# Down projection in half chunks over two PSUM banks, and one more unit whose heads VectorE sums

### Which function is being tuned?

```
xn = layernorm(x)
scores = einsum('bhqd,bhkd->bhqk', Q, K) * scale        # Q, K, V from xn
attn = softmax(scores, axis=1)                          # over the 16 heads
context = einsum('bhqk,bhkd->bhqd', attn, V)
for e in range(8):                                      # top 2 of 8 experts
    y = mlp(xn, expert_gate_w[e], expert_up_w[e], expert_down_w[e])
    out = out + where(sel[:, None], y * wmean, 0)
out = out + mlp(xn, shared_gate_w, shared_up_w, shared_down_w)
return x + context @ Wo.T + bo + out
```

### Which lines change?

The down projection goes in eight halves of ten products. Halves 0, 2 and 4 are written to bank 6 (that of Z and its reciprocals), the others to bank 7 (that of the context). Six halves are drained one by one, half a chunk each, and the last chunk whole. The drains stand at other places in VectorE's order: half 0 before the maximum of the second unit, halves 1 to 4 behind the maximum in the first four steps, half 5 behind the first product, the last chunk behind the third. TensorE's waits for drains follow, and the last twenty products are spread over two steps as 12 and 8. `BY_VECTOR` goes from 4 to 5: the heads of the fifth unit are summed by VectorE, behind its first product and the drain of half 5, and GpSimd's L591 and TensorE's `z_sum` begin with the sixth.

```diff
-        BY_VECTOR = 4
+        BY_VECTOR = 5
...
-        DOWN_BANK, DOWN_ORDER = 7, (2, 3, 0, 1)
+        DOWN_ORDER, DOWN_HALVES = (2, 3, 0, 1), 6
+        def down_bank(half):
+            return bank[6 if half in (0, 2, 4) else 7]
...
-                    act.wait_ge(s_dn, 1 if u == 2 else 2)
+                    act.wait_ge(s_dn, 2 if u == 2 else 4)
...
-            def add_mlp(c, count):
-                dve.wait_ge(s_dn, count)
-                rows = x_sb[:, 4 * c:4 * c + 4, :].rearrange("p t d -> p (t d)")
-                dve.tensor_tensor(rows, rows, bank[DOWN_BANK], ALU.add).then_inc(s_base, 1)
+            def add_mlp(i):
+                dve.wait_ge(s_dn, i + 1)
+                t0, t1 = (2 * (i % 2), 2 * (i % 2) + 2) if i < DOWN_HALVES else (0, 4)
+                c = DOWN_ORDER[i // 2]
+                rows = x_sb[:, 4 * c + t0:4 * c + t1, :].rearrange("p t d -> p (t d)")
+                dve.tensor_tensor(rows, rows, down_bank(i)[:, P * t0:P * t1], ALU.add).then_inc(s_base, 1)
...
                 u = u0 + j
+                front = isinstance(u, int) and u < 4
+                if isinstance(u, int) and u == 0:
+                    dve.wait_ge(s_xbo, 1)
+                    add_mlp(0)
                 if exists(u + 1):
                     max_over_heads(u + 1, (j + 1) % 2)
+                if front:
+                    add_mlp(u + 1)
                 if exists(u - LAG) and not (isinstance(u, int) and u - LAG >= LAST):
                     probabilities(u - LAG, j - LAG)
-                if isinstance(u, int) and u < CTX_LAG and u % 2 == 0:
-                    if u == 0:
-                        dve.wait_ge(s_xbo, 1)
-                    add_mlp(DOWN_ORDER[u // 2], u // 2 + 1)
+                if isinstance(u, int) and not front and u in (4, 6):
+                    add_mlp(u + 1 if u == 4 else DOWN_HALVES)
                 if by_vector(u):
                     z_of_first(u)
...
-                    if m % (4 * HT) == 0:
-                        wait(pe, s_base, m // (4 * HT))
-                    ins = pe.matmul(bank[DOWN_BANK][:, P * t:P * t + P], hid_of(c, p)[:, P * t:P * t + P],
+                    half, first, last = m // (2 * HT), m % (2 * HT) == 0, m % (2 * HT) == 2 * HT - 1
+                    if first and half >= 2 and half <= DOWN_HALVES:
+                        pe.wait_ge(s_base, half - 1 if half < DOWN_HALVES else DOWN_HALVES)
+                    ins = pe.matmul(down_bank(half)[:, P * t:P * t + P], hid_of(c, p)[:, P * t:P * t + P],
                                     down_sb[:, p, :], start=(p == 0), stop=(p == HT - 1))
-                    if m % (4 * HT) == 4 * HT - 1:
+                    if last and half != DOWN_HALVES:
                         ins.then_inc(s_dn, 1)
...
-                        pe.wait_ge(s_base, 4)
+                        pe.wait_ge(s_base, DOWN_HALVES + 1)
...
-                       (60, 70, 70), (71, 75, 80)]
+                       (60, 72, 72), (72, 72, 80)]
```

### What did one profiled run look like?

How to read it: one execution, slowest core, us unless ns; L and a number is a source line. 1 busy time by engine, 2 the same in 40 slices (tenths; PEclk the granted TensorE clock), 3 DMA queues, 4 the chain that set the end, 5 groups by cost and what they waited for, 6 DMA issues and landing times.

```text
span 1215.0 us, 38976 instructions
## 1 busy us (share of the span) xinstructions
PE 1202.3 (99%) x15747; PEld 783.1 (64%) x15747; DVE 1182.1 (97%) x676; ACT 866.0 (71%) x1978; POOL 1132.5 (93%) x813
## 2 busy tenths in 40 slices
PE   8999999999999999999999999999999999999998
PEld 4377666666666666666666666666666666666666
DVE  7689999999999999999999999999999999999998
ACT  6456777777777777777777677777777777777774
POOL 4548999999999999999999999999999999999997
PEclk9999999999999999999999999999999999999999
DMA  2510010001011100100010110010011101000000
GB/s 86 126 59 20 29 37 35 21 35 37 30 65 39 44 21 37 37 28 27 37 71 35 38 37 28 27 37 37 27 49 56 38 29 37 37 25 31 37 28 19
DMA packets 32996, 47.73 MB, mean 39 GB/s; under 512 B 14385, under 2 KB 18609, under 8 KB 32945
## 3 DMA queue, kind: packets, MB, share of 16 engines
q1 hardware_dynamic: 32944, 47.01, 11.1%
HBM read 26.03 MB, written 4.19 MB: 25 GB/s over the span
## 4 chain that ended last, share of the span: by engine, by line
PE 95%; DVE 2%; ACT 2%; issue 0%; DMA 0%; POOL 0%; DVEq 0%; ACTq 0%
PE context_bank L1250 26%; PE scores L1192 23%; PE normalizers L1268 22%; PE scores L1222 18%; PE scores L1148 1%; PE scores L1163 1%; PE context_bank L1096 1%; DVE mx L933 1%; ACT ex L742 0%; ACT ex L745 0%; PE scores L1276 0%; DVE stats L808 0%; DMA x_sb<-x 0%; PE context_bank L1284 0%; PE scores L1057 0%
## 5 line engine op out<-in xcount | busy, mean ns | idle before, releaser
L583 POOL TENSOR_TENSOR xnT<-ex 128x1024 f32<-128x1024 f32 x255 | 601.5, 2359 | 40.3 <-ACT ex L748 37.4
L933 DVE TENSOR_REDUCE mx<-scores 128x128 bf16<-128x2048 f32 x256 | 584.0, 2281 | 2.8 <-PE scores L1192 2.6
L941 DVE TENSOR_TENSOR ex<-ex,normalizers 128x2048 f32<-128x2048 f32 x250 | 568.6, 2275 | 1.9 <-ACT normalizers L699 1.8
L1250 PE MATMUL context_bank<-ex,v_st 128*32 128x128 f32 x8192 | 377.0, 281 | 0.1
L591 POOL TENSOR_TENSOR w_sb<-xnT 128x512 f32<-128x512 f32 x251 | 321.0, 1279 | 19.7
L1192 PE MATMUL scores<-q_st,k_st 72*128 72x128 bf16 x4096 | 326.0, 221 | 2.2 <-ACT ex L742 0.9
L1192 PEld LDWEIGHTS scores<-q_st,k_st 72*128 72x128 bf16 x4096 | 231.5, 97 | 111.7 <-issue 89.3
L1268 PE MATMUL normalizers<-w_sb,ident 128*128 128x128 f32 x2000 | 289.0, 287 | 0.0
L1250 PEld LDWEIGHTS context_bank<-ex,v_st 128*32 128x32 f32 x8192 | 178.6, 108 | 160.1 <-issue 105.2
L1268 PEld LDWEIGHTS normalizers<-w_sb,ident 128*128 128x128 f32 x2000 | 242.0, 191 | 48.4 <-issue 48.2
L1222 PE MATMUL scores<-mx,neg_ident 128*128 128x512 bf16 x1024 | 265.1, 381 | 1.3 <-DVE mx L933 1.2
(11 more groups left out here) (149 smaller groups left out, 313.3 us busy)
## 6 DMA issues: line engine op xcount, KB each, us to landing
k_st<-k_parts SPq DMA_DIRECT2D x64, 288.0 KB
v_st<-v_pad SPq DMA_DIRECT2D x64, 256.0 KB, 2.3
q_st<-q_parts SPq DMA_DIRECT2D x48, 96.0 KB
k_parts<-ex SPq DMA_DIRECT2D x12, 128.0 KB, 2.0
q_parts<-ex SPq DMA_DIRECT2D x12, 128.0 KB, 2.0
x_sb<-x SPq DMA_DIRECT2D x4, 256.0 KB, 3.7
out<-hid SPq DMA_DIRECT2D x3, 256.0 KB, 2.4
w_sb<-w SPq DMA_DIRECT2D x1, 640.0 KB, 4.3
```

The lines of the kernel that those rows point to most:

```text
L583: pool.tensor_tensor(sum2[:, j % 2, :], e[:, 0:1024], e[:, 1024:2048], ALU.add).then_inc(s_pair, 1)
L933: dve.tensor_reduce(mx[:, par, :], all_heads(par), AX.X, ALU.max).then_inc(s_m, 1)
L941: dve.tensor_tensor(e, e, r, ALU.mult).then_inc(s_p, 1)
L1250: ins = pe.matmul(ps_c[32 * jj:32 * jj + 32, P * s:P * s + P], v_st[:, (k // QS) % 2, h, :], ex[:, k % EBUF, P * h:P * h + P], start=False ...
```

### What were the times without the change?

| what | value |
|---|---|
| median of three runs | 1217.05 us (1217.02 to 1217.05) |
| profiled execution, its own time | 1217.0 us |
| its span | 1215.0 us |
| busy: PE (TensorE) | 1202.3 us, 99% |
| busy: DVE (VectorE) | 1182.1 us, 97% |
| busy: POOL (GpSimd) | 1132.5 us, 93% |
| busy: ACT (ScalarE) | 866.0 us, 71% |
| chain that ended last: PE | 95% |
| L933, maximum, DVE | x256, mean 2281 ns |
| L941, product, DVE | x250, mean 2275 ns |
| L583, 16 heads to 8, POOL | x255, mean 2359 ns |
| L591, 8 heads to 4, POOL | x251, mean 1279 ns |
| L557 and L564, reciprocal of a pair, POOL | x126 each, means 733 and 734 ns |
| L1096, down projection, PE | two passes per product, 160 in all, 64.4 to 100.5 us |

### Did it help?

Run time stayed within half a per cent, up by 0.34%.

The changed kernel takes 1221.33 us (median of seven runs, 1220.22 to 1222.38), the kernel before 1217.05 us (1216.89 to 1217.12): 1.0034 times as long, with a 95% interval of 1.0025 to 1.0044.

The account below looks back on a forecast made before the run. VectorE was taken to be busy until TensorE, which bounds the rest, waits for its maximum: a 4.9 us delay less 1.8 us of absorbed idleness leaves about 3.1 us. Forecast 1220.2 us, range 1216.8 to 1221.3 us.

Parts of the forecast that it names:

- The halves in two banks change little.: Down projection in the first seven units: splitting it into halves over two banks changes little by itself; no total given.
- TensorE's wait for the drain: TensorE's only wait for a drain, 0.83 us at 91.96 us, behind VectorE's first product: about 0.3 us shorter.
- The additions wait for GpSimd's instructions, each for one.: VectorE's three additions for the fifth unit (0.69, 0.42, 0.29 us): each loses one GpSimd instruction (2.35, 1.28, 0.73 us).
- The maximum that began at 91.82 us moves by some 4.9 us.: VectorE's next maximum after the fifth unit's sum, which is ready at 96.4 to 97.1 us: begins some 4.9 us later.
- VectorE's 1.76 us of idleness absorb part of that; 3.1 us remain, and nothing later gives them back.: Idle time before VectorE's next product takes up part of the maximum's delay: 4.9 - 1.8 = about 3.1 us stay lost.
- The other side: Strongest opposing case: additions slip between GpSimd's, maximum moves only 1.4 us, idleness swallows it, 1216.9 us; within 0.2% had 0.32.

### Why was the prediction right, and its sum too small?

The change made the kernel slower by 0.34%, the outcome to which the prediction gave a chance of 0.65; at 1221.33 us the median lies 1.13 us above the forecast and 0.03 us past the end of its range (1216.8 to 1221.3 us). The main cause of the 4.28 us is the sum of the fifth unit's heads on VectorE: its three additions, which read SBUF alone, wait for the GpSimd instructions that are under way, and the maximum that TensorE needs next stands behind them. With that sum added alone to the kernel before, the time was 1221.62 us against 1217.16; with the changed kernel left as it is and GpSimd made to wait until the sum is ready, it was 1216.91 us.

- *The halves in two banks change little.* Borne out: alone they took 1217.70 us, 0.54 us above the kernel before, and the interval of the ratio (0.9996 to 1.0014) spans 1. TensorE's wait for the drain went from 0.83 to 0.56 us, as forecast.
- *The additions wait for GpSimd's instructions, each for one.* The mechanism held, the first addition escaped: it began at 91.81 us, GpSimd's at 91.92 us, so it took 0.68 us, and the other two took 2.45 and 1.23 instead of 0.42 and 0.29 us. This is 2.97 us of waiting. With the sum added alone, where a whole chunk is drained ahead of it, GpSimd came first and all three waited (2.75, 1.37 and 0.70 us). Which engine is first was decided by a tenth of a microsecond.
- *The maximum that began at 91.82 us moves by some 4.9 us.* It moved by 4.09 us, because of the addition that escaped; with the sum added alone, where none escaped, by 4.82 us. This maximum is the seventh unit's; the prediction calls it the sixth's.
- *VectorE's 1.76 us of idleness absorb part of that; 3.1 us remain, and nothing later gives them back.* The size of the first half held: at TensorE's subtraction behind this maximum 2.60 of the 4.09 us were left, so 1.49 us were absorbed. But what absorbed them was TensorE: in the kernel before, this maximum ended at 94.11 us and TensorE, still at other work, came to it at 95.64 us, 1.53 us later. The second half is the step that failed: the sum put at nothing what the wait does to TensorE itself. TensorE stood idle for 3.17 us, its granted clock fell to 0.50, and its own work up to the following subtraction took 7.12 us where it took 5.44: the loss grew from 2.60 to 4.28 us. With products put on TensorE to keep it busy over the wait, its clock stayed at 1.00, this work took 5.48 us, the loss stayed at 2.65 us and the time was 1219.97 us, 2.81 us above the kernel before. So some 1.5 us of the 4.28 are the clock (4.28 - 2.81 by the times, 4.28 - 2.65 by the timelines). That the forecast of 3.1 us is near what the wait costs without the clock is in part luck: the delay was put 0.8 us too high and what is absorbed 0.3 us too high.
- *The other side: the additions slip between GpSimd's, the idle time swallows them, 1216.9 us.* That is what happened when GpSimd was made to wait: the maximum moved by 1.12 us, TensorE's subtraction came 0.36 us earlier than before, and the time was 1216.91 us.

The Trainium skill says on the page "SBUF — State Buffer", section "SBUF: two separate sides", that VectorE and GpSimd share one pair of ports, and that an instruction of VectorE with two SBUF inputs and one of GpSimd that reads SBUF exclude each other for a whole instruction, whichever starts first. The traces agree in both directions: 2.45 us for an addition of 0.42 us, and 2.77 us for a GpSimd addition of 2.35 us that began 0.11 us behind one of VectorE.

### What carries over to other kernels?

Before work is moved onto VectorE, look at where its operands lie and what GpSimd runs at that moment: three additions of 1.40 us in sum took 4.4 us here, and a wait on GpSimd, off the critical path, was enough to give that back. In a timeline such a wait does not stand in the idle time but in the duration of the instruction, so compare a row's duration with the same row elsewhere. And where a change makes TensorE idle for some microseconds, add to the sum that it may come back at half its clock, as it did here after 3.17 and after 4.06 us of idling.

### What did the runs show of the hardware?

- VectorE instructions that read one input from PSUM were not held up: the 250 products kept a mean of 2276 ns and the 256 maxima 2283 ns while GpSimd was busy 93% of the time. The maximum at 96.17 us took 2.28 us although GpSimd's L570 had begun 0.11 us before.
- In the changed kernel TensorE stopped at about 95.3 us, its granted clock was 1.00 up to 96.3 us, 0.91 in the next microsecond and 0.50 from 97.3 us on, before it worked again at 98.5 us. With the sum added alone it idled longer, 4.06 us, and the clock fell only after it had begun again: 1.00 up to 99 us, 0.94 in the next microsecond, 0.50 from 100 to 103 us. 0.50 and 1.00 are its two levels, 1.2 and 2.4 GHz. After waits of 0.2 to 0.8 us in this stretch it stayed at 1.00.
- The core's span scattered by 2.2 us between runs in the changed kernel and by 1.0 us with the sum added alone (four runs), the two in which the clock fell, against 0.5 us in the kernel before and 0.5 to 0.6 us in the other three, the one with TensorE kept busy among them. A run's mean granted clock was 0.997 to 0.999 in the first two and 0.999 to 1.000 in the others; but a run with the lower clock was not always the longer one, so why these two scatter stays open.
